# Two gated feed-forwards: products of 16 half batches computed ahead of the routing weights, and a different top-four

### What is the reference?

```python
# x: T x 128 tokens, E = 16 experts of 64 hidden features in 4 groups, TOP_K = 4, TOPK_GROUP = 2
scores = jax.nn.sigmoid(jnp.einsum('th,eh->te', x, gate_weight))
scores_for_choice = scores + e_bias[None, :]
grp = scores_for_choice.reshape(T, N_GROUP, E // N_GROUP)
group_scores = jax.lax.top_k(grp, 2)[0].sum(axis=-1)
_, group_idx = jax.lax.top_k(group_scores, TOPK_GROUP)
group_mask = jax.nn.one_hot(group_idx, N_GROUP).sum(axis=1)
score_mask = jnp.repeat(group_mask, E // N_GROUP, axis=1)
_, topk_idx = jax.lax.top_k(jnp.where(score_mask > 0, scores_for_choice, 0.0), TOP_K)
topk_weight = jnp.take_along_axis(scores, topk_idx, axis=1)
topk_weight = topk_weight / (topk_weight.sum(-1, keepdims=True) + 1e-20)   # kind 3: * 2.5
combine = (jax.nn.one_hot(topk_idx, E) * topk_weight[..., None]).sum(axis=1)
act = jax.nn.silu(jnp.einsum('th,eih->tei', x, gate_proj)) * jnp.einsum('th,eih->tei', x, up_proj)
y = jnp.einsum('teh,te->th', jnp.einsum('tei,ehi->teh', act, down_proj), combine)
```

### What was edited?

Both blocks become one. TensorE does the router products and then enters the pipeline at once. `weigh` and everything behind it runs 16 ticks later than before, and `act` gets 16 buffers instead of 2, so that 16 half batches of gate and up products, silu and multiply run while VectorE works on the routing, which is cut into 14 pieces, one after `multiply` in each of the first 14 ticks. The group score comes from a small network of max and min, the experts' rank from the eight-largest instruction (32 calls on 128 x 16) and, for ties at the fourth value, a scan. The split of x moves from VectorE to GpSimd; the split of the weights from GpSimd to ScalarE and VectorE. VectorE's stages are listed in another order, and all units of the pipeline are written out (`head=B`).

```diff
 def phase_gated_ffn(nc, R, A, kind):
...
+    AHEAD = 16
...
-                    for n, (half, w) in enumerate(((gate_half, W["gate"]), (up_half, W["up"]))):
-                        nc.gpsimd.tensor_scalar(half[0][:, :], w[:, :], 1.0, None, ALU.mult).then_inc(s_split, 1)
-                        pool.wait_ge(s_split, 2 * n + 1)
-                        nc.gpsimd.tensor_tensor(half[1][:, :], w[:, :], half[0][:, :].bitcast(F32), ALU.subtract) \
-                            .then_inc(s_split, 1)
...
-                    def rank_of(v, n, rank, tmp, cnt):
-                        link(V.memset(rank[:, :, :], 0.0))
-                        link(V.memset(cnt[:, :, n - 1], 0.0))
-                        for e in range(n - 1):
-                            k = n - 1 - e
-                            link(V.tensor_tensor(tmp[:, :, e + 1:], bcast_last(v[:, :, e], k), v[:, :, e + 1:],
-                                                 ALU.is_ge))
-                            V.tensor_tensor(rank[:, :, e + 1:], rank[:, :, e + 1:], tmp[:, :, e + 1:], ALU.add) \
-                                .then_inc(s_dve, 1)
-                            link.k += 1
-                            link(V.tensor_reduce(cnt[:, :, e], tmp[:, :, e + 1:], AX.X, ALU.add))
-                        link(V.tensor_tensor(rank[:, :, :], rank[:, :, :], cnt[:, :, :], ALU.subtract))
...
-                    rank_of(choice, E, rank, tmp, cnt)
-                    link(V.tensor_scalar(rank[:, :, :], rank[:, :, :], float(TOP), None, ALU.is_lt))
-                    link(V.tensor_tensor(score[:, :, :], score[:, :, :], rank[:, :, :], ALU.mult))
...
+        gate_half, up_half = R.v_half, [m.sb(f"up_{h}", E * I, dt=F32R) for h in ("high", "low")]
+        x_half = [m.sb(f"x_{n}", 2, P, dt=F32R) for n in ("high", "low")]
+        sil, act_t, wact, wactT = m.sb("sil", 2, H), m.sb("act", AHEAD, H), m.sb("wact", 2, H), m.sb("wactT", 2, H)
...
+                R.arrived(pe, f"g{kind}_router")
+                for b in range(B):
+                    mm = T.matmul(R.bank[7][:, b * E:(b + 1) * E], R.XNT[:, b, :], W["router"][:, :], start=True,
+                                  stop=True)
+                mm.then_inc(s_logits, 1)
                 R.arrived(pe, f"g{kind}_down")
-                pe.wait_ge(s_split, 4)
-                st = [(gate_up, 1), (turn, 3), (down, 4)]
+                pe.wait_ge(s_high, 2)
+                pe.wait_ge(s_split, 2)
+                st = [(gate_up, 1), (turn, 3 + AHEAD), (down, 4 + AHEAD)]
                 if not last:
-                    st.append((lambda u, d, g: norm.transpose(pe, u, d), 7, 1))
-                run_ticks(pe, B, 2, st)
+                    st.append((lambda u, d, g: norm.transpose(pe, u, d), 7 + AHEAD, 1))
+                run_ticks(pe, B, 2, st, head=B)
...
+                R.arrived(act, f"g{kind}_gate")
+                for half, w in ((gate_half, W["gate"]), (up_half, W["up"])):
+                    nc.scalar.activation(half[0][:, :], w[:, :], ACT.Identity).then_inc(s_high, 1)
+                act.wait_ge(s_logits, 1)
+                nc.scalar.activation(score[:, :, :].rearrange("p b e -> p (b e)"), R.bank[7][:, :], ACT.Sigmoid) \
+                    .then_inc(s_score, 1)
                 nc.scalar.preload_act_table(ACT.Silu)
-                st = [(silu, 1), (copy, 3)]
+                st = [(silu, 1), (copy, 3 + AHEAD)]
                 if not last:
-                    st.append((lambda u, d, g: norm.store(act, u, d), 7, 1))
-                run_ticks(act, B, 2, st)
+                    st.append((lambda u, d, g: norm.store(act, u, d), 7 + AHEAD, 1))
+                run_ticks(act, B, 2, st, head=B)
...
+                def split_x(u, d, g):
+                    wait(pool, s["up"], 2 * (u - 1))
+                    nc.gpsimd.tensor_scalar(x_half[0][:, d, :], row(R.XNT, u), 1.0, None, ALU.mult) \
+                        .then_inc(s["xh"], 1)
+                    pool.wait_ge(s["xh"], u + 1)
+                    nc.gpsimd.tensor_tensor(x_half[1][:, d, :], row(R.XNT, u), x_half[0][:, d, :].bitcast(F32),
+                                            ALU.subtract).then_inc(s["xs"], 1)
+                st = [(split_x, 0, 0)]
                 if not last:
-                    run_ticks(pool, B, 2, [(lambda u, d, g: norm.root(pool, u, d), 5, 1)])
+                    st.append((lambda u, d, g: norm.root(pool, u, d), 5 + AHEAD, 1))
+                run_ticks(pool, B, 2, st, head=B)
...
-                def split_x(u, d, g):
-                    wait(dve, s["up"], 2 * (u - 1))
-                    V.tensor_scalar(x_half[0][:, d, :], row(R.XNT, u), 1.0, None, ALU.mult).then_inc(s["xh"], 1)
-                    wait_alone(dve, R, s["xh"], u + 1)
-                    V.tensor_tensor(x_half[1][:, d, :], row(R.XNT, u), x_half[0][:, d, :].bitcast(F32),
-                                    ALU.subtract).then_inc(s["xs"], 1)
...
+                def choose():
+                    dve.wait_ge(s_score, 1)
+                    R.arrived(dve, f"g{kind}_bias")
+                    link(V.tensor_tensor(choice[:, :, :], score[:, :, :], bcast_mid(W["bias"][:, :], B), ALU.add))
+                def group_scores():
+                    V.tensor_tensor(hi[:, :, :], pairs[:, :, 0:2], pairs[:, :, 2:4], ALU.max).then_inc(s_route, 1)
+                    link.k += 1
+                    link(V.tensor_tensor(lo[:, :, :], pairs[:, :, 0:2], pairs[:, :, 2:4], ALU.min))
+                    V.tensor_tensor(high_lo, hi[:, :, 0], hi[:, :, 1], ALU.min).then_inc(s_route, 1)
+                    link.k += 1
+                    V.tensor_tensor(low_hi, lo[:, :, 0], lo[:, :, 1], ALU.max).then_inc(s_route, 1)
+                    link.k += 1
+                    link(V.tensor_tensor(gr, hi[:, :, 0], hi[:, :, 1], ALU.max))
+                    link(V.tensor_tensor(high_lo, high_lo, low_hi, ALU.max))
+                    link(V.tensor_tensor(gr, gr, high_lo, ALU.add))
+                    link(V.memset(grank[:, :, :], 0.0))
+                    link(V.memset(gcnt[:, :, G - 1], 0.0))
+                def group_rank(e):
+                    link(V.tensor_tensor(gtmp[:, :, e + 1:], bcast_last(group[:, :, e], G - 1 - e), group[:, :, e + 1:],
+                                         ALU.is_ge))
+                    V.tensor_tensor(grank[:, :, e + 1:], grank[:, :, e + 1:], gtmp[:, :, e + 1:], ALU.add) \
+                        .then_inc(s_route, 1)
+                    link.k += 1
+                    link(V.tensor_reduce(gcnt[:, :, e], gtmp[:, :, e + 1:], AX.X, ALU.add))
+                def keep_groups():
+                    dve.wait_ge(s_made, G + 2)
+                    link(V.tensor_tensor(grank[:, :, :], grank[:, :, :], gcnt[:, :, :], ALU.subtract))
+                    link(V.tensor_tensor(grank[:, :, :], grank[:, :, :], later[:, :, :], ALU.add))
+                    link(V.tensor_scalar(grank[:, :, :], grank[:, :, :], float(TOPG), None, ALU.is_lt))
+                    link(V.tensor_tensor(c4, c4, bcast_last(grank[:, :, :].rearrange("p b g -> p (b g)"), E // G),
+                                         ALU.mult))
+                    if kind == 3:
+                        link(V.tensor_scalar(gtmp[:, :, :], grank[:, :, :], 1e9, -1e9, ALU.mult, ALU.add))
+                        link(V.tensor_tensor(c4, c4, bcast_last(gtmp[:, :, :].rearrange("p b g -> p (b g)"), E // G),
+                                             ALU.add))
+                def best_of(b0, b1):
+                    for b in range(b0, b1):
+                        V.max(best[:, b, :], choice[:, b, :]).then_inc(s_route, 1)
+                        link.k += 1
+                def against_fourth():
+                    dve.wait_ge(s_route, link.k)
+                    fourth = bcast_last(best[:, :, TOP - 1], E)
+                    V.tensor_tensor(above[:, :, :], choice[:, :, :], fourth, ALU.is_gt).then_inc(s_route, 1)
+                    link.k += 1
+                    link(V.tensor_tensor(ties[:, :, :], choice[:, :, :], fourth, ALU.is_equal))
+                def place_ties():
+                    V.tensor_reduce(n_above[:, :], above[:, :, :], AX.X, ALU.add).then_inc(s_route, 1)
+                    link.k += 1
+                    link(V.tensor_tensor_scan(place[:, :, :].rearrange(rows), first[:, :, :].rearrange(rows),
+                                              ties[:, :, :].rearrange(rows), 0.0, ALU.mult, ALU.add))
+                    link(V.tensor_tensor(place[:, :, :], place[:, :, :], bcast_last(n_above[:, :], E), ALU.add))
+                def keep_best():
+                    link(V.scalar_tensor_tensor(out=place[:, :, :], in0=place[:, :, :], scalar=float(TOP),
+                                                in1=ties[:, :, :], op0=ALU.is_le, op1=ALU.mult))
+                    link(V.tensor_tensor(place[:, :, :], place[:, :, :], above[:, :, :], ALU.add))
+                def weights():
```

(103 more changed lines are left out.)

### Where does the old version spend its time?

One profiled execution on the slowest core, in us unless ns is written; L12 is line 12 of the kernel. 1 busy time (PEld: TensorE's weight loads), 2 busy tenths in 40 slices (PEclk: granted clock), 3 DMA queues, 4 the chain that ended last, 5 costly groups with the idle time before them and its releaser, 6 DMA issues. The chain is left out here.

```text
span 2072.8 us, 50134 instructions
## 1 busy us (share of the span) xinstructions
PE 1663.2 (80%) x14781; PEld 1328.5 (64%) x14781; DVE 1333.6 (64%) x4094; ACT 1070.3 (52%) x3602; POOL 907.2 (44%) x1065
## 2 busy tenths in 40 slices
PE   5688468999999984587388887399958888864999
PEld 4455347888888864477266565288845555554888
DVE  3488785666666643013478886677737999857665
ACT  1466115666676751244277775044427777722444
POOL 5488443333333333644366664111169999620000
PEclk9999999999999995799599999599978999976999
DMA  6233010000000001464000000000000000000000
GB/s 250 64 90 91 27 52 4 2 0 0 0 0 0 0 1 40 118 163 136 24 11 9 9 8 5 0 1 0 0 13 17 17 15 15 9 1 3 13 11 14
DMA packets 66449, 63.80 MB, mean 31 GB/s; under 512 B 9920, under 2 KB 51792, under 8 KB 65968
## 3 DMA queue, kind: packets, MB, share of 16 engines
q1 hardware_dynamic: 63344, 56.40, 9.4%
q0 software_dynamic: 3008, 6.19, 0.9%
HBM read 53.28 MB, written 9.27 MB: 30 GB/s over the span
## 5 line engine op out<-in xcount | busy, mean ns | idle before, releaser
L1256 ACT ACTIVATE a_prob<-bank,a_neg_max 128x128 f32<-128x128 f32 x1024 | 292.5, 421 | 35.8 <-DVE a_neg_max L1035 35.4
L875 ACT ACTIVATE a_prob<-bank,a_neg_max 128x128 f32<-128x128 f32 x512 | 180.8, 379 | 126.8 <-DVE a_neg_max L799 126.8
L1171 PE MATMUL bank<-ident,a_prob 128*128 128x128 f32 x1024 | 167.4, 287 | 69.7 <-DVE a_probT L1042 60.6
L1035 DVE TENSOR_REDUCE a_neg_max<-bank 128x4 f32<-128x512 f32 x256 | 163.9, 682 | 69.0 <-PE bank L1161 69.0
L1171 PEld LDWEIGHTS bank<-ident,a_prob 128*128 128x128 f32 x1024 | 112.1, 143 | 119.4 <-ACT a_prob L1256 73.8
L855 POOL TENSOR_TENSOR a_prob<-a_prob,a_rden 128x512 f32<-128x512 f32 x128 | 130.6, 1040 | 127.4 <-DVE a_rden L837 127.3
L1004 POOL TENSOR_TENSOR a_qk_rstd<-a_qk_var,minus_half 128x32 f32<-128x32 f32 x32 | 173.9, 5436 | 18.0 <-DVE a_normed L1074 17.0
L172 POOL TENSOR_TENSOR a_ln_rstd<-a_ln_var,minus_half 128x1 f32<-128x1 f32 x96 | 53.1, 554 | 222.4 <-DVE a_ln_var L167 222.4
L799 DVE TENSOR_REDUCE a_neg_max<-bank 128x4 f32<-128x512 f32 x128 | 82.5, 686 | 102.4 <-PE bank L714 99.1
L1898 DVE TENSOR_TENSOR mlp_act<-bank,mlp_sil 128x512 f32<-128x512 f32 x128 | 88.3, 689 | 80.9 <-ACT mlp_sil L1864 52.0
L1266 ACT ACTIVATE a_probT<-bank 128x512 f32<-128x512 f32 x128 | 82.3, 643 | 104.4 <-PE bank L1171 104.4
(11 more groups left out here) (375 smaller groups left out, 4675.1 us busy)
## 6 DMA issues: line engine op xcount, KB each, us to landing
mlp_w_slot<-in_f_w1b SPq DMA_DIRECT2D x46, 258.0 KB, 2.7
m_mb<-running_max_rows SPq DMA_DIRECT2D x32, 256.0 KB, 3.2
f_w<-in_experts SPq DMA_DIRECT2D x64, 64.0 KB, 1.7
a_cv<-in_ctxT SPq DMA_DIRECT2D x64, 64.0 KB, 1.8
mlp_x_slot<-expert_rows SPq DMA_DIRECT2D x46, 64.5 KB, 2.3
X<-in_x SPq DMA_DIRECT2D x4, 512.0 KB, 5.9
ctxT<-in_ctxT SPq DMA_DIRECT2D x1, 2048.0 KB, 11.4
f_w<-in_f_w SPq DMA_DIRECT2D x1, 2048.0 KB
```

The costliest lines, as they stand in the source:

```text
L875: ins = nc.scalar.activation(prob[:, h, odd, i * P:(i + 1) * P], R.bank[2 + odd][:, i * P:(i + 1) * P], ACT.Exp, bias=neg_max[:, odd, i:i ...
L1035: V.tensor_reduce(neg_max[:, q, :], sc, AX.X, ALU.max, negate=True).then_inc(s["maxed"], 1)
L1171: mm = T.transpose(R.bank[TURN_BANK][:, i * P:(i + 1) * P], prob[:, d, q, i * P:(i + 1) * P], R.ident[:, :])
L1256: ins = nc.scalar.activation(prob[:, d, q, i * P:(i + 1) * P], R.bank[2 + q][:, i * P:(i + 1) * P], ACT.Exp, bias=neg_max[:, q, i:i + 1])
```

### How long did it take before?

| | before |
|---|---|
| time, median of 3 runs | 2076.91 us (2074.51 to 2078.12) |
| time of the profiled execution | 2074.55 us |
| its span, first to last instruction | 2072.8 us |
| TensorE (PE) busy | 1663.2 us, 80% |
| VectorE (DVE) busy | 1333.6 us, 64% |
| ScalarE (ACT) busy | 1070.3 us, 52% |
| GpSimd (POOL) busy | 907.2 us, 44% |
| mean granted TensorE clock, of full speed | 0.927 |

### Did it help?

Slower: a run takes 1.2% more time than it did.

The changed kernel takes 2102.02 us (median of 4 runs, 2094.78 to 2105.05) against 2075.71 us before (2074.43 to 2078.12): ratio 1.0124, 95% interval 1.0102 to 1.0146, so 26 us slower. The profiled execution took 2102.97 us, its span is 2101.1 us, 28.3 us longer than that of before. The router product of kind 3 starts 14.3 us later than before (1857.24 against 1842.90), and from its end to the end of the span it is 230.1 us against 216.1: each kind lost 14 us.

The account below looks back on a forecast made before the run. TensorE was taken to bound the pipeline. Per kind, 42 us of stalls less 29 us saved at the head made 13 us more, 26 us for both kinds: 2103 us, range 2078 to 2125.

Parts of the forecast that it names:

- the two parts that the forecast had named: Per kind: 29 us saved at the head, 42 us lost as TensorE waits for the residual in the pipeline.
- The parts of the stall: Every second pipeline tick: TensorE stands from turn's end through weigh 0.69, residual 0.28 and signals 0.15 us before down.
- the 1.35 that it went on with: Down starts at 5.7 instead of 4.37: 1.35 us lost per batch, 42 us in 31 batches of a kind.
- the parts of the head: Router product to tick 17: 16 multiplies with gaps 12 us, routing 19 us, first silu 3 us; head given as 35.
- Its 19 us for the routing: VectorE's routing in the head: about a dozen 512-wide passes, the rest small; eight-largest and scan were guesses.
- The saving: Router to end, each kind: 187 us against 216 before, 29 us saved.
- TensorE's remaining work at its full pace: After the head: 46 x 1.4 = 64 us of gate and up, 64 x 1.33 = 85 us of turn and down.
- 18 halves ahead: During the head TensorE finishes 17 to 18 halves of gate and up, so 46 remain.
- The strongest way to the other side: TensorE and VectorE settle into an offset with the residual done in time: about 2020 us; chance of any faster result 0.17.

### Why was the prediction right?

The time. 2103 us was forecast, 2102.02 us measured, with the loss made of the two parts that the forecast had named, and both near their size. That it came within 1 us is in part luck. The parts of the stall as the forecast listed them (0.17 us to the end of the transposes, weigh 0.69, residual 0.28, signals 0.15) add up to 1.29 us, not the 1.35 that it went on with, and the parts of the head (12, 19 and 3 us) to 34 us, not 35; with these sums the loss would have been about 20 us in the whole, not 26. Its 19 us for the routing held two instructions of which it had no row.

The main cause: VectorE's list of stages had weigh put ahead of the residual add. A weigh waits for a transpose that TensorE does in the same tick; the residual, ready since the tick before, stands behind it in VectorE's program; and TensorE's down products, right behind the transposes, wait for that residual, because all batches share one result buffer. In every second tick TensorE, the engine that bounds this stage, stood still (two ticks took 6.82 us instead of 5.44). With the residual put first again, and nothing else, the kernel took 2019.72 us instead of 2102.02, so the order costs 82.3 us, 1.33 us in 62 batches; the forecast had 1.35 us in 62, 84 us. That it is a wait for the buffer, and not VectorE's order as such, is shown by a second result buffer in kind 3 alone: 41.9 us less with the order kept. That such a stall needs nothing else of the change is shown by the old kernel with its residual put last: 2182.67 us (one run) instead of 2073.54. In that one the multiply, waiting for the up product of the same tick, is what holds the residual back, and not the weigh.

The saving. The forecast gave 29 us per kind for running 16 half batches ahead of the weights, from a head of 35 us between router and first late weigh, and TensorE's remaining work at its full pace. The head took 33.0 us, and the changed kernel with the residual put first needs 188.5 us from the router's end to the end of the span, against 216.1 before: 27.6 us. The head was shorter than assumed because the 16 multiplies took 9.6 us and not 12: their records are 0.69 us long, but the next instruction mostly starts 0.6 us after them. Routing took 19.2 us (19 forecast), the first multiply came after 2.9 us (3 forecast), and VectorE stood idle for another 1.3 us, for which there was no term.

With the residual first the head was 32.1 us, and what follows it 156.4 us, longer than the 152 assumed. The forecast had TensorE 18 halves ahead when the first late weigh begins; the up product of the seventeenth half had stood waiting 2.03 us for VectorE's multiply, until 0.46 us before that weigh, so that about 47.3 halves were left and not 46, 1.7 us. And in the last 19 ticks only transposes and down products are left; eight pairs of these ticks took 2.93 us each and not 2.66, because the residual comes late for down again in these: 2.2 us. That leaves 0.5 us open. The change's idea is sound, then, worth about 54 us of 2074 in the whole; the exchange of two stages spent it and 26 us more.

The strongest way to the other side was that TensorE and VectorE settle into an offset in which the residual is done in time, 2020 us. They don't: the wait was 1.14 us in every second tick of the pipeline to its end. The transposes that hold the weigh and the products that wait for the residual are neighbours in one tick of TensorE, so that the wait closes a loop in each pair of ticks: no head start of either engine outlasts it. The number was the right one for a kernel without the stall (2019.72 us), by another way than the one named.

The Trainium skill ("PSUM — Partial Sum Buffer", section "Engine vs sequencer instructions") says that the queues of ScalarE, VectorE and GpSimd are strictly first in, first out. The trace agrees: VectorE stood idle 1.20 us ahead of a weigh with a residual ready behind it.

What went wrong was a forecast made later. With the residual put behind the multiply as well, the changed kernel took 2167.65 us, 65.6 us more, where 45 had been expected. That counted the multiply in all 31 batches of a kind, where the last ones have none, so that the waits grew by 36.5 us; and it held TensorE's clock at full speed, where the granted clock fell to 0.87 and 0.89 in two stretches of 40 us, and the same matmuls kept TensorE busy 29.7 us longer.

### What carries over to other kernels?

In a software pipeline with in-order engines the order of stages within a tick is part of the design: put first what releases the bounding engine and whose own input is oldest, and behind it what waits for work of the same tick. Write down for each wait of the bounding engine which stages stand ahead of its releaser in that engine's list, and what they wait for; where the chain comes back to the bounding engine in the same tick, each of its links is paid in full. A second buffer at that one wait cures it as well, at the price of a bank; a third buffer for what the weigh writes might open the loop at its other wait, but no run tried that. And a long lag added between stages, like the 16 ticks here, does not loosen a loop whose two ends were shifted by the same lag.

### What did the runs show of the hardware?

- Waits of 1.14 us once per 6.82 us left TensorE at a granted clock of 1.00 in the pipeline, and so did waits of 1.55 to 1.58 us once per 7.2 to 7.4 us in the old kernel with its residual last. With waits of 1.96 us, of which the next mostly came 7.65 to 9.35 us later, the clock went down and up again and again: it was 0.87 to 0.96 over stretches of 40 us, and in the end TensorE was busy 29.7 us longer, nearly as much as the 36.5 us of added waits. The Trainium skill ("TensorE: Matmul & The Clock Gate", section "A second HAM failure mode: psum-queue depth-cycling") tells of a kernel in which frequent small idle times of TensorE made the clock swing between its two levels; the trace agrees, with matmuls of 0.39 and 0.63 us in turn behind waits of 1.96 us.
- The router's matmuls, 16 columns each, held TensorE busy 13.80 us without a gap and the granted clock stayed at 0.50 (1857 to 1874 us in the kernel after). The 512-column matmuls that follow from 1870.88 on took 0.63 us at first and 0.40 us from 1876.52 on.
- The eight-largest instruction on 128 x 16 has records of 157 to 171 ns, which overlap: eight of them back to back took 0.70 us; the scan over 512 columns took 1213 ns, 1.75 times an ordinary pass of 692 ns.
